# Weighing and summing expert results of three token tiles on TensorE instead of ScalarE, GpSimd and VectorE

**Trace summary.** One profiled execution on the slowest core, in us unless ns is written; L12 is line 12 of the kernel. 1 busy time (PEld: TensorE's weight loads), 2 busy tenths in 40 slices (PEclk: granted clock), 3 DMA queues, 4 the chain that ended last, 5 costly groups with the idle time before them and its releaser, 6 DMA issues.

```text
span 632.8 us, 10379 instructions
## 1 busy us (share of the span) xinstructions
PE 541.5 (86%) x3356; PEld 405.8 (64%) x3356; DVE 392.2 (62%) x1090; ACT 355.3 (56%) x846; POOL 323.9 (51%) x255
## 2 busy tenths in 40 slices
PE   7999998999999999996997987855899969999700
PEld 5865676777777777775643765645854856777500
DVE  3943246688788879999872653338856715655443
ACT  4856688999899989998334322003423206666401
POOL 2000000577687778888227777723017753666613
PEclk9999899999999999997999799885899979999955
DMA  8886900013211311420095693159962236551172
GB/s 293 281 287 243 362 1 0 2 67 133 68 66 66 133 66 66 133 70 0 3 379 173 214 351 110 69 185 378 313 120 97 91 132 204 152 153 69 38 243 89
DMA packets 53245, 93.34 MB, mean 148 GB/s; under 512 B 5552, under 2 KB 41800, under 8 KB 52944
## 3 DMA queue, kind: packets, MB, share of 16 engines
q1 hardware_dynamic: 44112, 75.05, 35.4%
q0 software_dynamic: 6912, 15.61, 7.3%
q10 hardware_dynamic: 2176, 2.10, 1.0%
HBM read 68.62 MB, written 27.39 MB: 152 GB/s over the span
## 4 chain that ended last, share of the span: by engine, by line


## 5 line engine op out<-in xcount | busy, mean ns | idle before, releaser
L633 POOL DMA_INDIRECT results_dram<-yb,row_put x80 | 80.3, 1003 | 49.4 <-DVE yb L1822 30.8
L592 POOL TENSOR_TENSOR y_ssm<-y_ssm,weighted 128x1024 f32<-128x1024 f32 x32 | 75.5, 2362 | 43.1 <-DVE weighted L1515 42.9
L1509 DVE TENSOR_TENSOR_SCAN bank<-bank,drive 128x512 f32<-128x512 f32 x64 | 78.5, 1227 | 1.9 <-POOL drive L573 0.3
L573 POOL TENSOR_TENSOR drive<-du_sb,b_bc 128x1024 f32<-128x1024 f32 x32 | 75.6, 2364 | 2.6 <-DMA c_bc<-bc_dram 2.6
L1141 ACT ACTIVATE probs<-probs,negmax 128x256 f32<-128x256 f32 x128 | 63.3, 501 | 7.9 <-DVE negmax L1488 7.8
L1141 ACT ACTIVATE sh_up<-bank 128x192 f32<-128x192 f32 (+2 forms) x56 | 21.9, 391 | 81.4 <-PE bank L923 47.8
L801 PE MATMUL bank<-vo_w,attT 128*128 128x256 f32 x256 | 62.5, 388 | 1.2 <-ACT attT L1141 0.7
L793 PE MATMUL bank<-ctxT,qT 128*128 128x256 f32 (+1 forms) x256 | 62.4, 388 | 0.0
L849 PE MATMUL bank<-probsT,ctxN_cur 128*128 128x512 f32 x128 | 60.7, 597 | 1.3 <-ACT probsT L1141 1.3
L787 PEld LDWEIGHTS bank<-xnT,qk_w 128*128 128x128 f32 x256 | 48.6, 190 | 19.3 <-issue 13.9
L787 PE MATMUL bank<-xnT,qk_w 128*128 128x256 f32 (+1 forms) x256 | 60.6, 379 | 0.0
(11 more groups left out here) (198 smaller groups left out, 1106.3 us busy)
## 6 DMA issues: line engine op xcount, KB each, us to landing
ew<-in_experts_w SPq DMA_DIRECT2D x16, 768.0 KB, 7.7
b_bc<-bc_dram SPq DMA_DIRECT2D x16, 512.0 KB, 3.6
c_bc<-bc_dram SPq DMA_DIRECT2D x16, 512.0 KB, 4.7
slots_dram<-zeros SPq DMA_DIRECT2D x3, 2048.0 KB, 16.1
ew<-in_experts_gu SPq DMA_DIRECT2D x1, 6144.0 KB, 27.9
fold_w<-in_fold_w SPq DMA_DIRECT2D x8, 640.0 KB, 6.4
results_dram<-zeros SPq DMA_DIRECT2D x2, 2048.0 KB, 15.9
xb<-results_dram SPq DMA_DIRECT2D x8, 512.0 KB, 8.9
```

The lines of the kernel that those rows point to most:

```text
L573: nc.gpsimd.tensor_tensor(drive[:, c, :], du_sb[:, c, :], b_bc[:, BC_BUF[j], :], ALU.mult).then_inc(drive_set, 1)
L592: nc.gpsimd.tensor_tensor(y_ssm[:, c, :], y_ssm[:, c, :], weighted[:, c, :], ALU.add).then_inc(y_added, 1)
L633: nc.gpsimd.indirect_dma_start(out=moe.results, out_offset=bass.IndirectOffsetOnAxis(ap=row_put[:, 2 * s + u:2 * s + u + 1], axis=0), in_= ...
L1509: v.tensor_tensor_scan(bank[STATE_BANK][:], bank[DECAY_BANK[h]][:], drive[:, c, r], 0.0, ALU.mult, ALU.add).then_inc(scan_done, 1)
```

**Old kernel.**

| | us |
|---|---|
| median of 3 runs | 637.02 (634.99 to 638.42) |
| profiled execution, its own time | 634.55 |
| its span in the trace | 632.8 |
| TensorE busy | 541.5 (86%) |
| VectorE busy | 392.2 (62%) |
| ScalarE busy | 355.3 (56%) |
| GpSimd busy | 323.9 (51%) |

**Reference program.**

```python
# layer 0, mixture of 64 experts (E = 64, K = 4)
topk_scores, topk_idx = jax.lax.top_k(scores, K)
topk_scores = topk_scores / topk_scores.sum(-1, keepdims=True)
...
yb = jnp.einsum('ech,ehd->ecd', h, Wd)
y = yb[eid, jnp.minimum(pos, CAP - 1)] * (w * valid)[:, None]
out = jnp.zeros((N, Dx), x.dtype).at[tok].add(y)
...
# layer 1, mixture of 32 experts: acc is the output so far, w_e an expert's weight per token
y = h @ dn_w.T
return (acc + w_e[:, None] * y, None)
...
x = x + _L0_xattn_ref(_layernorm(x, axis=-1), ctx_1024, mask_BxS2_bf1, ...)
x = x + _L0_ffn_ref(_layernorm(x, axis=-1), ...)
x = x + _L1_xattn_ref(ctx_1024, _layernorm(x, axis=-1), ...)
x = x + _L1_ffn_ref(_layernorm(x, axis=-1), ...)
```

**Patch.** For the tiles 6, 7 and 5, ScalarE writes twelve diagonal matrices (the identity scaled by the weights of one tile and choice), and TensorE multiplies the loaded results by them, summing the four choices of a tile in PSUM; VectorE adds the sums to `xr` with two instructions. VectorE itself now combines the tiles 0 to 4, and GpSimd takes no part. Ahead of the weighing TensorE issues 100 (layer 0) or 130 (layer 1) `keep_warm` matmuls, as soon as the last `yb` is copied and its own earlier work is done. The output of layer 1 is stored in the order 0-1, 2-3, 6-7, 4-5.

```diff
--- before.py
+++ after.py
@@ -16,7 +16,9 @@
 U8 = mybir.dt.uint8
 ALU = mybir.AluOpType
 ACT = mybir.ActivationFunctionType
-DVE_TILES = 6
+DVE_TILES = 5
+COMBINE_ORDER = ((0, 1), (2, 3), (4,))
+LATE_TILES = 6, 7, 5
 AX = mybir.AxisListType.X
 
 P = 128
@@ -89,7 +91,7 @@
 TURN_BANKS = {0: 0, 1: 1, 3: 4}
 
 WARM = {"first loads": 6, "last sequence's norm": 10, "mixer's norm": 30, "layer 1's norm": 28,
-        "layer 1's tokens": 24}
+        "layer 1's tokens": 24, "results": (100, 130)}
 LATE_SCATTERS = 4
 TABLE_BANK = 0
 BC_BUFS = 3
@@ -271,6 +273,13 @@
         yg = [flat.rearrange("p (n k d) -> p n k d", n=4, k=TOPK)
               for flat in (head[:], hshT[:].rearrange("p j t -> p (j t)"), xb[:].rearrange("p n u d -> p (n u d)"))]
 
+        diagonals = [xbT[:].rearrange("p b c t -> p (b c t)")[:, n * P:(n + 1) * P] for n in range(2 * TOPK)]
+        diagonals += [hT[:].rearrange("p b u t -> p (b u t)")[:, n * P:(n + 1) * P] for n in range(TOPK)]
+
+        def diagonal(a, k):
+
+            return diagonals[LATE_TILES.index(a) * TOPK + k]
+
         def out_bank(moe, q):
 
             return bank[4 + (q + 2) % 4 if moe is moe0 else 4 + q]
@@ -351,8 +360,8 @@
                 self.early_h = EARLY_H[n]
                 self.before = 0 if n == 0 else ROWS0 // STEP
                 self.combined = sem(f"combined{n}")
-                self.scaled = sem(f"results_scaled{n}")
-                self.late_combined = sem(f"late_combined{n}")
+                self.diagonals_ready = sem(f"diagonals_ready{n}")
+                self.late_weighed = sem(f"late_weighed{n}")
 
 
         y_stored = [sem(f"y_stored_{k}") for k in range(STORES)]
@@ -473,7 +482,7 @@
                                  t["experts1_d"][part * half:(part + 1) * half].rearrange("e p d -> p e d")
                                  ).then_inc(down1_loaded, 16)
 
-                sp.wait_ge(moe0.combined, DVE_TILES)
+                sp.wait_ge(moe0.combined, TILES)
                 load(0)
                 load(1)
 
@@ -498,12 +507,9 @@
                 load_tokens1()
                 result_loads(moe1)
             if stop >= 4:
-                for a in range(0, TILES, 2):
-
-                    if a < DVE_TILES:
-                        sp.wait_ge(moe1.combined, a + 2)
-                    else:
-                        sp.wait_ge(moe1.late_combined, a + 2 - DVE_TILES)
+                for a, tiles in ((0, 2), (2, 4), (6, 7), (4, 8)):
+
+                    sp.wait_ge(moe1.combined, tiles)
                     sp.dma_start(dst_tokens(out)[:, a:a + 2, :], xr[:, a:a + 2, :]).then_inc(out_stored, 16)
                 sp.wait_ge(out_stored, 16 * TILES // 2)
             else:
...
@@ -668,27 +673,12 @@
                     for s in range(moe.steps):
                         store(s)
 
-            def combine(moe):
-
-                for k in range(TOPK):
-                    for a in range(DVE_TILES, TILES):
-                        pool.wait_ge(moe.scaled, k * (TILES - DVE_TILES) + a - DVE_TILES + 1)
-                        ins = nc.gpsimd.tensor_tensor(xr[:, a, :], xr[:, a, :], results(moe, a)[:, k, :], ALU.add)
-                        if k < TOPK - 1:
-                            steps.mark(ins)
-                        else:
-                            ins.then_inc(moe.late_combined, 1)
-                    if k < TOPK - 1:
-                        steps.settle()
-
             if stop >= 2:
                 shared_h(moe0)
                 expert_tokens(moe0)
-                combine(moe0)
             if stop >= 4:
                 shared_h(moe1)
                 expert_tokens(moe1)
-                combine(moe1)
 
 
         @block.tensor
@@ -1091,6 +1081,19 @@
                     turn_hidden(moe.steps - 1, AHEAD - 1, False)
                     down1(moe.steps - 1, AHEAD - 1, False, four_experts(mybir.EngineType.PE, pair_e, moe.steps))
 
+            def weigh_late(moe):
+
+                pe.wait_ge(moe.y_copied, moe.steps)
+                keep_warm(bank[2], WARM["results"][0 if moe is moe0 else 1])
+                pe.wait_ge(moe.diagonals_ready, 1)
+                for n, tiles in enumerate(((6, 7), (5,))):
+                    pe.wait_ge(results_loaded[tiles[0] // 2], 64 if moe is moe1 else 32)
+                    for a in tiles:
+                        for k in range(TOPK):
+                            ins = mm(bank[n][:, a % 2 * D:(a % 2 + 1) * D], diagonal(a, k), results(moe, a)[:, k, :],
+                                     start=(k == 0), stop=(k == TOPK - 1))
+                    ins.then_inc(moe.late_weighed, 1)
+
             def feed_forward(moe, n):
                 turn_norm(n)
                 route(moe, 4 * min(n, 2))
@@ -1110,13 +1113,13 @@
                 experts(moe)
                 if moe is moe0:
                     shared_out(moe)
+                weigh_late(moe)
 
             if stop >= 2:
                 feed_forward(moe0, 1)
             if stop >= 3:
 
                 pe.wait_ge(moe0.sh_y_added, 4)
-                pe.wait_ge(results_loaded[2], 32)
                 keep_warm(bank[7], WARM["mixer's norm"])
 
                 for b in range(BATCH):
@@ -1386,13 +1389,11 @@
                 if moe is moe1:
                     copy_hidden(moe.steps - 1, (moe.steps - 1) % 2)
 
-                act.wait_ge(moe.sh_y_added, 4)
-                for k in range(TOPK):
-                    for a in range(DVE_TILES, TILES):
-                        if k == 0:
-                            act.wait_ge(results_loaded[a // 2], 64 if moe is moe1 else 32)
-                        run(results(moe, a)[:, k, :], results(moe, a)[:, k, :], ACT.Copy, scale=wts[:, k, a:a + 1]
-                            ).then_inc(moe.scaled, 1)
+                act.wait_ge(moe.y_copied, moe.steps)
+                for a in LATE_TILES:
+                    for k in range(TOPK):
+                        ins = run(diagonal(a, k), ident[:], ACT.Copy, scale=wts[:, k, a:a + 1])
+                ins.then_inc(moe.diagonals_ready, 1)
 
             if stop >= 2:
                 feed_forward(moe0, 1)
@@ -1857,9 +1858,9 @@
                     dve.wait_ge(moe.sh_y_added, 4)
 
 
-                for first in range(0, DVE_TILES, 2):
+                for tiles in COMBINE_ORDER:
                     for k in range(TOPK):
-                        for a in (first, first + 1):
+                        for a in tiles:
                             if k == 0:
                                 dve.wait_ge(results_loaded[a // 2], 64 if moe is moe1 else 32)
                             c = k * TILES + a
@@ -1872,11 +1873,15 @@
                         steps.settle()
                     if moe is moe0:
 
-                        dve.wait_ge(moe.combined, first + 2)
-                        for a in (first, first + 1):
+                        dve.wait_ge(moe.combined, tiles[-1] + 1)
+                        for a in tiles:
                             steps.mark(v.bn_stats(stats[:, a, :], xr[:, a, :]))
-                dve.wait_ge(moe.combined, DVE_TILES)
-                dve.wait_ge(moe.late_combined, TILES - DVE_TILES)
+                for n, (a, b) in enumerate(((6, 8), (5, 6))):
+                    dve.wait_ge(moe.late_weighed, n + 1)
+                    v.tensor_tensor(xr[:, a:b, :], xr[:, a:b, :],
+                                    bank[n][:, a % 2 * D:].rearrange("p (a d) -> p a d", d=D), ALU.add
+                                    ).then_inc(moe.combined, b - a)
+                dve.wait_ge(moe.combined, TILES)
 
             if stop >= 2:
                 feed_forward(moe0, 1)
```

More of the change, by code:

```diff
@@ L514, in _ @@
                 else:
-                    sp.wait_ge(moe0.combined, DVE_TILES)
-                    sp.wait_ge(moe0.late_combined, TILES - DVE_TILES)
+                    sp.wait_ge(moe0.combined, TILES)
                 sp.dma_start(dst_tokens(out), xr[:]).then_inc(out_stored, 16)
```

**Outcome.** New time over old: 1.0206, so slower.

| | before | after |
|---|---|---|
| median of 4 runs each, one beside the other, us | 636.06 | 648.76 (646.24 to 654.28) |
| profiled execution, span, us | 632.8 | 647.1 |
| last copy of `yb` ends | 599.36 | 609.54 |
| last addition to `xr` ends | 625.05 | 644.54 |
| from there to the end of the span | 7.75 | 2.56 |

The changed kernel is slower by 2.1%: ratio 1.0206, 95% interval 1.0133 to 1.0279. That it is slower is clear of the noise; whether by more than 2% is not. The loss has two large parts, one in each layer, and a gain at the very end hides some of it.

A forecast was written before the change was run, and what follows sets the result against it. The prediction took both layers' ends to be bound by the landing of results, then VectorE, with fillers now delaying the weighing. Layer 0's plus 5.5 and the end's plus 7.5 us brought 637.0 to 650.0 us, range 645.0 to 654.0.

The forecast's parts named there:

- The price of a filler: Fillers ahead of the weighing in both layers: a call costs 0.20 to 0.24 us, say 0.213.
- the prediction's rival: Both layers' fillers: 0.12 us a call, ending as results land; both ends about 2.5 us earlier, 632.0 us; chance of faster 0.04.
- Layer 0, forecast 5.5 us later: Layer 0's combination: 100 fillers, then twelve weighings, make sums and statistics 6 us later; a warm TensorE returns about 0.5.
- the half microsecond: After layer 0's statistics: a TensorE already at the 2.4 GHz level gives back about 0.5 us.
- The end, forecast 7.5 us later: Layer 1's combination: 130 fillers last 27.7 us, twelve weighings 5.2; last addition at 632.8 us against 625.05.
- the last stores: End of the kernel: the stores follow the last addition; no change in their time was forecast.
- The sum: Whole kernel: 637.0 us plus 13.0 us gives 650.0 us.
- a slow pace: VectorE's sums on tiles 4 and 5: 0.70 us an operation against 0.45 on tiles 0 and 1; the change removes it.

**Why the prediction was right, and which of its terms were not.**

The main cause of the slower time is the number of filler matmuls that TensorE issues ahead of the weighing. They are first in its queue, so the weighing can't start before they are through, and they outlast VectorE's wait for its own last results by 7.5 us in layer 0 and 7.9 us in layer 1. With 55 and 75 instead of 100 and 130, and nothing else changed, the kernel took 626.6 us instead of 648.8, and was faster than the kernel before (ratio 0.9865, interval 0.9792 to 0.9938). The 55 surplus calls in layer 1 alone cost 11.0 us (637.6 against 626.6).

What the change wins once its fillers fit is not the work of the diagonal matrices alone. The two profiled spans are 9.4 us apart: 4.7 us of it lie in the sums and statistics of the two layers, and 4.7 behind the last addition, where the kernel no longer ends with work on GpSimd. No run separates the matrices' share of the first 4.7 us from that of a VectorE which GpSimd no longer slows; four additions on GpSimd, put back at the end, took back 1.6 of the 1.8 us won in the sums there.

- **The price of a filler.** A `keep_warm` call leaves two matmul records in the trace. The prediction gave a call 0.20 to 0.24 us, took 0.213, and so gave 100 calls 21.3 us. They took 22.5 us, and 130 took 29.3 where 27.7 was forecast: 0.225 us a call. The low bound of 0.20 came from a misread window: a window of 2 us with 20 records counts also those that only reach into it, and one in the middle of the changed kernel's fillers (430 to 432 us) counts 21, where 100 calls in 22.5 us make 17.8. (With 55 calls in layer 0 the 130 took 30.9 us; in that trace the granted clock was 0.50 for about 3.4 us of them.) Had a call cost one record's time, the 0.12 us of the prediction's rival, 100 calls would have taken 12 us. By the Trainium skill ("FP8 and Floating Point Precision", section "TensorE Precision Notes") a true float32 matmul is four passes, and by the Trainium skill ("TensorE: Matmul & The Clock Gate", section "Wait — 56ns, not 53.3ns?") a warm pass of 128 columns takes 56 ns with its fixed part: an estimate of 0.224 us a call, which the trace bears out with 0.225.
- **Layer 0, forecast 5.5 us later.** The sums and statistics were forecast 6 us later and came 6.9 later, the fillers alone being 1.2 us dearer. The step that failed is the half microsecond that a warm TensorE was to give back ahead of layer 1's routing: instead the granted clock fell to 0.50 there for some 7 us, and the stretch took 2.4 us more. It did so in all three traces with 100 fillers in layer 0 and in none of the three with 55; with no fillers it fell for 3.4 us. Nor was the half microsecond there to be had: with 55 fillers the clock was 1.00 from layer 0's sums to the routing, and the stretch took 25.5 us against 25.6 before. Another 1.2 us were lost among the experts. In both traces of the changed kernel the clock was at 0.50 there for a further 3.4 us, and in the six traces without that fall the same stretch took 1 us less; why it fell isn't shown.
- **The end, forecast 7.5 us later.** The moments that the prediction names, 632.8 against 625.05 us, are 7.75 us apart, not 7.5. From the last copy of the experts' output to the last addition the changed kernel took 9.3 us more; of the 1.8 us above the forecast, 1.6 are the price of the fillers.
- **Nothing forecast behind the last addition.** That is where the sum missed a term of 5.2 us. The kernel before ended 7.75 us after VectorE's last instruction, the changed one 2.56 us. The prediction took those 7.75 us for the last stores and kept them. But in the kernel before the DMA engines moved nothing from 628 us on, and the span ended at 632.8. The run with 55 and 75 fillers and four needless additions on GpSimd at the end shows what set the end: it ended 9.5 us after GpSimd's last instruction, the kernel before 9.3, and 8.3 us after VectorE's last where it was 3.0 without them, which is 5.3 us of the 6.1 that the additions cost. GpSimd's share in the combination had cost its place at the end of the program, and taking it out was a gain of its own.
- **The sum.** Forecast were 13.0 us, measured 12.7. Of the two profiled spans, which lie 14.3 us apart, the terms that came out too small, 0.9 us in layer 0's sums, 2.9 at the clock, 1.2 among the experts and 1.8 at the end's sums, are mostly offset by the 5.2 us that were missed at the end and by a start 0.35 us earlier. The two large losses came where the prediction had them and for its reason, fillers ahead of the weighing. That the total came so near is luck: errors of 6.8 and 5.2 us, one each way, nearly cancelled.
- **VectorE without GpSimd beside it.** The prediction read 0.70 us an operation as a slow pace against 0.45. Without GpSimd four operations on one tile took 2.04 us; with four additions on GpSimd beside them 3.13 us, so it is GpSimd that slows them. The Trainium skill ("SBUF — State Buffer", section "SBUF: two separate sides") has the two engines share a pair of ports when VectorE has two inputs in SBUF, one waiting out the other's whole instruction. That VectorE is slower beside GpSimd agrees. That whole instructions take turns does not: GpSimd's additions took 0.72 us each both beside VectorE and, in the kernel before, with VectorE idle, so in turns the eight would have needed 4.9 us (four of 0.72 and four of 0.51) and not 3.13. GpSimd's spans in a profile are rough, but to fit turns these would have to be over twice too long.

**What to carry to other kernels.**

Filler matmuls that keep TensorE warm are an item of its queue like any other: size them by calls times the measured time of a call, so that they end when the awaited data land, and err on the short side. With none the kernel took 3.5 us more than with 55 and 75, as TensorE started cold; with 45 and 55 too many it took 22 us more. Where the clock can fall, leave room for it: it fell where nothing had been forecast and cost 2.4 and 1.2 us. When an engine is taken off a tail, look at the time between the last instruction of any engine and the end of the span as well, since an idle end can belong to the engine that worked last.

**What the runs showed of the hardware.**

- The span ended 9.3 and 9.5 us after GpSimd's last instruction in the two kernels in which GpSimd computed at the end, and 2.5 to 3.6 us after VectorE's last in the six traces in which GpSimd had finished over 20 us before the end. The DMA engines were idle in the last 4.8 us of both kernels that end the long way. What fills the 9.4 us the traces don't say.
- VectorE's operations on 128x256 float32, with both inputs in SBUF, took 0.51 us alone and 0.78 us beside GpSimd's additions of the same shape; GpSimd's took 0.72 us both there and with VectorE idle, and up to 0.92 beside VectorE in the kernel before.
- The granted clock fell to 0.50 though TensorE had hardly been idle since the shared output began at 405 us, after narrow matmuls (33 columns) had taken the place of the fillers. The Trainium skill ("TensorE: Matmul & The Clock Gate", section "What's actually happening") has the clock follow recent activity, and the moment of a change vary with the phase of a free-running measure. Here the fall came at the same place of the program in three traces, one of which ran 3.75 us later than another, and with 55 fillers not at all. In the trace with 55 and 130 fillers it fell to 0.50 for 3.4 us among the fillers themselves, and in the other two traces with 130 it stayed at 1.00 there, so a stream of fillers doesn't secure the clock.
